# Two message-passing layers: one-hot column numbers and direction numbers read from PSUM

### What is the reference?

```python
# layer 0: src -> message -> mean over dst
h = silu(edge_attr_16 @ Wfc1); w = h @ Wfc2            # 192 weights per edge
mid0 = w0 * e0 * sh0                                   # e0, e1: features of the source node
mid1 = w3 * einsum('eum,em->eu', e1, sh1)              # sh0, sh1 (3 numbers): edge_attr_4
mid2 = w1[:, :, None] * e0[:, :, None] * sh1[:, None, :]
mid3 = w2[:, :, None] * e1 * sh0[:, :, None]
n = segment_sum(mid, dst) / count                      # then small matmuls, residual, layernorm
# layer 1: dst's features -> message -> sum over src
sh1 = sqrt(3) * edge_attr_3 / norm
w = relu(edge_feature @ W_fc1) @ W_fc2                 # 224 weights per edge
agg = segment_sum(products(w, x[dst], sh1), src) / 32  # then gates, residual, layernorm
```

### Which lines change?

The column numbers are copied once per loop into the unused columns of the weights' PSUM tile, and the one-hot reads them there; it is now 128 columns wide per tile instead of 125 (TensorE reads the first 125). In the first loop ScalarE copies the step's three direction numbers (`sh`) to PSUM in a fourth part of its turn, and VectorE waits for that copy before its first product. One tensor_tensor with a broadcast operand takes the place of two tensor_scalar.

```diff
+        def iota_ps(k, b):
+            n = fc2[k].shape[1]
+            return pw[:, b, 0:TILE // (PW - n), n:PW]
+        def sh_ps(b):
+            return pw[:, b, 2, 192:192 + T * 3].rearrange("p (t m) -> p t m", m=3)
...
 # ScalarE, end of body(s, u, turn)
-                turns(act, k, body, 2)
+                    s3 = s - 3
+                    if k == 0 and is_step(s3):
+                        act.wait_ge(weighted[0], s3 + 1)
+                        nc.scalar.copy(sh_ps((u + 1) % 2), rowsM[:, (u - 3) % UN, :].rearrange("p (t w) -> p t w", t=T)[:, :, 1:4]).then_inc(sh_in, 1)
+
+                turns(act, k, body, 3 if k == 0 else 2)
...
 # VectorE
+            def lay_iota(k):
+                for b in range(2):
+                    to = iota_ps(k, b)
+                    last = cp(to, iota[:, 0:TILE].rearrange("p (a c) -> p a c", c=to.shape[2]))
+                last.then_inc(s_lay, 1)
...
-                            sh = R[:, :, 1:4].unsqueeze(3)
+                            sh = sh_ps(b).unsqueeze(3)
...
-                        n = T // PARTS[k]
-                        for h in range(PARTS[k]):
-                            klh = kl_bulk[:, bass.ds(s * T + h * n, n)] if k == 0 else kl[:, h * n:h * n + n]
-                            last = ts(klh, key[:, h * n:h * n + n],
-                                      blk125[k][:, bass.ds(s * PARTS[k] + h, 1)], None, ALU.subtract)
-                        last.then_inc(P, 1)
+                        kls = kl_bulk[:, bass.ds(s * T, T)] if k == 0 else kl[:, :]
+                        of = blk125[k][:, bass.ds(s * PARTS[k], PARTS[k])].unsqueeze(2).to_broadcast([128, PARTS[k], T // PARTS[k]])
+                        tt(kls.rearrange("p (h n) -> p h n", h=PARTS[k]), key.rearrange("p (h n) -> p h n", h=PARTS[k]), of, ALU.subtract).then_inc(P, 1)
+
+                        def one_hot():
+                            i_ps = iota_ps(k, b)
+                            a, c = i_ps.shape[1:]
+                            tt(hot[:, b, :, :].rearrange("p t (a c) -> p t a c", c=c), i_ps.unsqueeze(1).to_broadcast([128, T, a, c]),
+                               kls.unsqueeze(2).unsqueeze(3).to_broadcast([128, T, a, c]), ALU.is_equal).then_inc(P, 1)
...
                         if k == 0:
                             dve.wait_ge(scaled[0], s + 1)
+                            dve.wait_ge(sh_in, s + 1)
...
-                            tt(hot[:, b, :, :], iota[:, 0:BN].unsqueeze(1).to_broadcast([128, T, BN]),
-                               kl_bulk[:, bass.ds(s * T, T)].unsqueeze(2).to_broadcast([128, T, BN]), ALU.is_equal).then_inc(P, 1)
+                            one_hot()
```

More of the change, by code:

```diff
@@ L167, in gnn_kernel @@
         hot_all = sb("hot", [128, 2, STEP])
-        hot = hot_all[:, :, 0:T * BN].rearrange("p b (t n) -> p b t n", t=T)
+        hot = hot_all[:, :, :].rearrange("p b (t n) -> p b t n", t=T)
         kl = sb("kl", [128, T])
@@ L286, in gnn_kernel @@
         s_keyt = sem("s_keyt")
+        s_lay = sem("s_lay")
+        sh_in = sem("sh_in")
         s_keyrow = sem("s_keyrow")
@@ L731, in body @@
                             for t in range(h * n, h * n + n):
-                                last = mm(pa[0:BN, h if PARTS[k] == 2 else b3, 0:mw], hot[:, b3, t, :], msg[:, b3, t, 0:mw],
+                                last = mm(pa[0:BN, h if PARTS[k] == 2 else b3, 0:mw], hot[:, b3, t, 0:BN], msg[:, b3, t, 0:mw],
                                           start=(t == h * n), stop=(t == h * n + n - 1))
@@ L782, in _ @@
             pe.wait_ge(s_ev[0], 3 * NB)
+            pe.wait_ge(s_lay, 1)
             edge_loop(0)
@@ L812, in _ @@
             sort_schedule(lambda level, j, n: None, turn, place)
+            pe.wait_ge(s_lay, 2)
             edge_loop(1)
@@ L1290, in body @@
                             after(1)
-                            tt(hot[:, b, :, :], iota[:, 0:BN].unsqueeze(1).to_broadcast([128, T, BN]),
-                               kl[:, :].unsqueeze(2).to_broadcast([128, T, BN]), ALU.is_equal).then_inc(P, 1)
+                            one_hot()
                             tt(A4[:, :, 0:2, :], comps(224, 2), comps(96, 2), ALU.subtract).then_inc(P, 1)
@@ L1430, in _ @@
             link(nc.vector.memset(msg[:, :, :, CNT:CNT + 1], 1.0))
+            dve.wait_ge(s_kron, 1)
+            lay_iota(0)
             edge_loop(0)
@@ L1487, in _ @@
             dve.wait_ge(s_clear, 2)
+            dve.wait_ge(x_out, NSTEP[0])
+            lay_iota(1)
             edge_loop(1)
```

### Where does the old version spend its time?

One profiled execution on the slowest core, in us unless ns is written; L12 is line 12 of the kernel. 1 busy time (PEld: TensorE's weight loads), 2 busy tenths in 40 slices (PEclk: granted clock), 3 DMA queues, 4 the chain that ended last, 5 costly groups with the idle time before them and its releaser, 6 DMA issues. The chain is left out here.

```text
span 3132.5 us, 64320 instructions
## 1 busy us (share of the span) xinstructions
PE 2678.8 (86%) x11384; PEld 1581.5 (50%) x11384; DVE 2602.7 (83%) x6057; ACT 1717.4 (55%) x5224; POOL 1719.8 (55%) x1675
## 2 busy tenths in 40 slices
PE   3479899989998988897777876999999999999986
PEld 1235454445545444585566653444444444444446
DVE  6079999999999998626867745999999999999975
ACT  3433333333333333222333335888888888888854
POOL 0067777777777777201000005777777777777730
PEclk9999999999999999856999998999999999999995
DMA  9956666666666666402889994333333333333340
GB/s 243 316 99 100 99 101 96 99 97 97 99 99 97 99 99 94 36 1 62 224 216 222 225 225 113 88 88 88 87 88 88 87 88 88 87 88 88 87 39 26
DMA packets 628729, 349.82 MB, mean 112 GB/s; under 512 B 437796, under 2 KB 567491, under 8 KB 628282
## 3 DMA queue, kind: packets, MB, share of 16 engines
q0 software_dynamic: 85808, 191.51, 28.8%
q1 hardware_dynamic: 320800, 74.69, 14.8%
q10 hardware_dynamic: 222048, 82.76, 10.4%
HBM read 269.80 MB, written 138.18 MB: 130 GB/s over the span
## 5 line engine op out<-in xcount | busy, mean ns | idle before, releaser
L623 PE MATMUL pa<-msg,hot 128*125 128x449 f32 (+1 forms) x3328 | 1432.5, 574 | 159.3 <-DVE msg L1278 103.6
L575 POOL DMA_INDIRECT ring<-table,ring x832 | 849.4, 1021 | 385.4 <-issue 210.2
L623 PEld LDWEIGHTS pa<-msg,hot 128*125 128x125 f32 x3328 | 601.5, 191 | 809.5 <-issue 686.4
L912 ACT ACTIVATE gsh<-ring 128x160 f32<-128x160 f32 x832 | 287.9, 417 | 516.5 <-DMA ring<-table,ring 438.9
L1208 DVE TENSOR_TENSOR acc<-acc,pa 125x449 f32 (+1 forms) x832 | 525.0, 631 | 11.2 <-PE pa L623 10.9
L605 POOL DMA_INDIRECT ring<-rows,idx x416 | 427.1, 1027 | 188.2 <-issue 188.2
L605 POOL DMA_INDIRECT x_all<-rows,idx x416 | 428.1, 1029 | 126.7 <-issue 125.8
L623 PE MATMUL pw<-fc,hT 64*128 64x192 f32 (+1 forms) x3328 | 431.8, 358 | 0.0
L623 PE MATMUL pw<-x_all,hot 125*128 x1664 | 333.1, 331 | 89.9 <-issue 75.9
L922 ACT ACTIVATE gsh<-x_all 128x160 f32<-128x160 f32 x1248 | 408.4, 421 | 0.1
L922 ACT ACTIVATE gsh<-ring 128x160 f32<-128x160 f32 x1248 | 408.4, 420 | 0.0
(11 more groups left out here) (234 smaller groups left out, 3285.7 us busy)
## 6 DMA issues: line engine op xcount, KB each, us to landing
rows<-msg ACTq DMA_DIRECT2D x208, 320.0 KB, 5.4
keyb<-keyD SPq DMA_DIRECT2D x104, 256.0 KB, 4.7
ordE<-in_edge_attr POOLq DMA_DIRECT2D x1, 19880.0 KB, 120.4
rows<-ordE SPq DMA_DIRECT2D x208, 64.0 KB
rows<-ordE ACTq DMA_DIRECT2D x208, 64.0 KB
ring<-table,ring POOLq DMA_INDIRECT x832
ring<-ord SPq DMA_DIRECT2D x416, 16.0 KB
ring<-ordM SPq DMA_DIRECT2D x416, 10.0 KB
```

The costliest lines, as they stand in the source:

```text
L575: pool.indirect_dma_start(gath[:, u % SL, t * F:(t + 1) * F], None, table, bass.IndirectOffsetOnAxis(ap=src_t, axis=0)).then_inc(gathered[ ...
L623: return nc.tensor.matmul(o, l, r, start=start, stop=stop)
L912: last = nc.scalar.activation(x_sh0[:, b2, t, :], gath[:, u2 % SL, t * F:(t + 1) * F], ACT.Copy, scale=rowsM[:, u2, t * META:t * META + 1])
```

### What were the times without the change?

| | before |
|---|---|
| median of 3 runs | 3137.44 us (3129.27 to 3138.11) |
| profiled execution: time / span | 3134.2 / 3132.5 us |
| TensorE matmul busy | 2678.8 us (86%) |
| VectorE busy | 2602.7 us (83%) |
| ScalarE busy | 1717.4 us (55%) |
| GpSimd busy | 1719.8 us (55%) |

### What happened to the run time?

Slower: a run takes 1.8% more time than it did.

The changed kernel takes 3189.89 us (median of 4 runs, 3188.79 to 3197.58) against 3135.4 us (3129.27 to 3138.11, 4 runs). The ratio over the runs is 1.0182, 95% interval 1.0159 to 1.0205 (the two medians alone give 1.0174): slower, by 54.5 us.

A forecast was written before the change was run, and what follows sets the result against it. The prediction took VectorE and the gathers to pace both loops of 208 steps, with ScalarE's order adding a wait in the first. Its terms: 3137 + 127 - 12 = 3252 us; predicted 3250 us, between 3200 and 3290.

The forecast's parts named there:

- +127 us for the first loop: First loop: VectorE waits for scalings and copy, so a step goes from 5.31 to about 5.92 us, 0.61 us more, 208 times.
- -12 us for the second: Second loop: one subtraction for two saves 0.1 us, less 0.01 for the wider one-hot; counted as 0.06 us a step.
- this ring: First loop: VectorE's products 4.12 us, four scalings and copy 1.47 us, two hand-overs 0.25 us; new period 5.84 us.
- 0.25 us for two hand-overs: First loop: the prediction's own estimate for the hand-overs between VectorE and ScalarE, some 0.25 us of the 5.84 us period.
- 0.08 us for late gathers: First loop: late gathers should lift the step's mean from 5.84 to about 5.92 us.
- The base of 5.31 us: First loop, kernel before: average step (1199.8 - 403.8) / 150 = 5.31 us, from which the 0.61 us increase was counted.
- The way to a faster kernel: First loop: PSUM operands free GpSimd's gathers and the copy lands in time; perhaps 0.3 us a step gained, 3060 us; faster 0.05.

### Why was the prediction right in its cause and too high in its size?

The prediction was 3250 us, slower by two terms: +127 us for the first loop and -12 us for the second. The kernel took 3189.9 us. The direction came from the right mechanism and not by luck; the step that failed is the pricing of both terms.

The main cause of the measured outcome is the place of one small copy in ScalarE's program order. In the changed kernel the direction numbers of a step are copied behind the scalings for the next step, and those wait for the last product of the step before. So VectorE, which in the kernel before ran on while ScalarE scaled ahead, must sit through scalings and copy in every step. Before, the gathers paced the first loop; now this ring of last product, scalings, copy and first product does. Adding only such a copy and its wait to the kernel before, with nothing reading the copy, took the first loop from 5.334 to 5.818 us a step and the kernel from 3132.2 to 3240.4 us. Moving the copy one turn earlier in the changed kernel, with all reads from PSUM kept, took the step from 5.786 to 5.079 us and the kernel to 3049.0 us.

- *The wait and its direction.* The prediction read this ring from the code and forecast a slower kernel. That held: VectorE waited for the copy in 207 of 208 steps, 225.5 us in all.
- *Its size in the first loop.* This is the first mis-sized term. The prediction had +127 us; the trace has +94 us (5.334 to 5.786 us a step). The parts read from the trace of the kernel before were right: products 4.12 us forecast, 4.14 measured; scalings and copy 1.47 and 1.45. The failed step is what had been added without a row, which was too much: 0.25 us for two hand-overs, measured 0.03 + 0.13 = 0.16 us; and 0.08 us for late gathers, measured 5.786 - 5.75 = 0.04 us, for the slower ring left the gathers time: from 300 to 1200 us ScalarE's scalings had waited 369.3 us for gathers in the kernel before, and not at all in the changed one. The base of 5.31 us came from part of the loop; the whole loop's is 5.33 us.
- *The second loop's gain.* This is the second mis-sized term. The prediction said that one subtraction would save 0.1 us, less 0.01 us for the wider one-hot, and cut that to 0.06 us a step, -12 us, "as the gathers are nearly as slow as VectorE". Measured: 0.17 us a step, -36 us. Two steps failed. The one subtraction holds VectorE for 0.07 us where the two held it for 0.26, so it saves 0.19 us and not 0.1. And the gathers held nothing back: VectorE was busy 896.1 of 900 us in the second loop before (2100 to 3000 us). The gathers did look nearly as slow, 4 x (1.03 + 0.30) = 5.32 us of the step's 5.38, but VectorE's differences of scaled rows had made one in four of them longer: that one took 1.29 us, the others 0.95 us, and it took 1.11 us in the changed kernel. The mean gather fell from 1.03 to 0.98 us as the step fell. With the single subtraction alone the loop's step was 5.207 us; the one-hot read from PSUM added nothing.
- *The way to a faster kernel.* The prediction's rival was that operands in PSUM let the gathers run freer, with the copy in time after all, and the first loop 0.3 us a step shorter. Its mechanism is real: the mean gather of the first loop fell from 1.021 to 0.945 us in the changed kernel. Its condition, the copy in time, was not met, so the time went into the wait. With the copy a turn earlier the loop gained 5.334 - 5.079 = 0.25 us a step against the kernel before.

Of the 57 us by which the two loops' forecast (+127 - 12 = +115 us) was above the measured sum of +58 us, 33 lie in the first and 24 in the second.

### What carries over to other kernels?

When work for a step is added to an engine, look what stands ahead of it in that engine's order and what that waits for: a copy of 0.16 us behind another step's wait turned a loose pipeline into a ring and cost 0.45 us a step against the kernel before, 0.71 us against the same kernel with the copy a turn earlier. Where an engine is busy the whole stretch, price a saving by the time between starts, and don't discount it for a neighbour that this engine never waited for: the neighbour's time may itself contain waiting for this engine. Allowances read from no row (hand-overs, lateness) were the larger part of the first loop's miss; read them from an existing hand-over of the same engines.

### What did the runs show of the hardware?

A gather issued by GpSimd became longer when it met a VectorE product whose operands are both in SBUF. In the kernel before, from 300 to 1200 us, 518 of 679 gathers took 0.94 to 0.96 us. Of the others this one started beside the 768-wide product and took 1.78 us:

```profile
805.98 1.78 POOL L575 DMA_INDIRECT ring<-table,ring  x1 [0.30 <-issue]
806.00 0.95 DVE L1275 TENSOR_TENSOR msg<-tq,ring 128x768 f32<-128x768 f32 x1
```

The kernel with the unread copy had the same meeting in its timeline:

```profile
801.01 0.95 DVE L1282 TENSOR_TENSOR msg<-tq,ring 128x768 f32<-128x768 f32 x1
801.06 1.72 POOL L577 DMA_INDIRECT ring<-table,ring  x1 [0.30 <-issue]
```

Both gathers ended 0.81 to 0.82 us after the product. That holds for all the longer ones: the timelines of the kernel before, from 300 to 1200 us, have 161 gathers of over 0.97 us, and each ended 0.81 to 0.83 us after one of the three first-loop products with both operands in SBUF, which are the 384-wide product of gathered rows and direction numbers (70 gathers), the 500-wide one-hot (25) and the 768-wide product (66). The longest took 1.794 us. In the changed kernel and in the one with the copy a turn earlier, where one operand of each of the three is in PSUM, the longest took 0.958 us. The Trainium skill, page "SBUF — State Buffer", section "Who interferes with whom", says that a VectorE instruction with two SBUF inputs contends with a GpSimd instruction that reads SBUF, and one with at most one does not; these durations agree.

Moving the one-hot's operand alone to PSUM left the mean gather of the first loop at 1.018 us, though no gather was longer for the one-hot any more. What gathers took over 0.948 us had come to 10.6 us at the one-hot and 29.2 us at the 768-wide product with the single subtraction alone (300 to 1200 us); with the one-hot's operand in PSUM as well it was 0 and 40.6 us, as the gathers then met the 768-wide product earlier in its course (0.25 us behind its start on average, 0.42 us with the subtraction alone).

VectorE's time between the starts of small instructions was not the same for two kinds: two subtractions of 2 columns with a per-partition operand took 0.26 us, one tensor_tensor of 4 columns 0.07 us.
